# Attention values weighted in four column groups of TensorE, and expert choices sorted so that the first and last expert share one block of rows

### Which function is being tuned?

```python
scores = einsum('bhqd,bhkd->bhqk', q, k) * scale
attn = softmax(scores);  out = einsum('bhqk,bhkd->bhqd', attn, v)      # then out @ w_proj + b_proj
...
logits = gelu(xf @ w_r1 + b_r1) @ w_r2 + b_r2
top_p, top_i = top_k(softmax(logits), 2);  top_p /= top_p.sum(-1)
for _ in range(2):
    ctx = concat([integrated, v])
    shared_ctrl = gelu(ctx @ w_s1 + b_s1) @ w_s2 + b_s2                # 3 x 128: alpha, beta, gate
    ...
    hidden = gelu(ctx_e @ expert_w1[top_i] + b1)                       # for both chosen experts
    ctrl = hidden @ expert_w2[top_i] + expert_b2[top_i]                # 3 x 128 for each choice
    x_r, v_r = inl(ctrl, ...)                                          # weighted with top_p and summed
    integrated = integrated + halt * refined * integration_weight
```

### What does the change do?

The value products change sides: a block of 32 columns of the values (16, and 16 of ones) stands as weights in one of four column groups, and 512 columns of probabilities pass; the four groups are two heads by two halves of the queries. The result, 128 rows by 512, is copied to SBUF and turned back by four 128x128 float32 transposes for each pair of heads. The two choices of a token are sorted by the expert's number, so that expert 0 can only be the first and expert 7 only the second; these two form the last block of hidden rows, and each choice multiplies only its own half of the rows, with the biases laid out in the same halves. The weights of the choices are swapped accordingly, the experts' weights are reordered on the host, and the order strings in MERGE are new (not shown).

```diff
@@ constants
-VC = HD + 2
+VC = 32
+ORDER = (1, 2, 3, 4, 5, 6, 0, 7)
+MB = MC - 1
...
+def some_queries(ap, half):
+    return ap.rearrange("p (t h q) -> p h t q", h=2, q=P)[:, half]
...
+                        rows, e = slice(64 * half, 64 * half + 64), ORDER[2 * m + half]
+                        if m < MB:
+                            sp.dma_start(mask[rows, lane, m], choice_rows[b, :, e, tokens].unsqueeze(0
+                                         ).to_broadcast([64, 2, CH])).then_inc(mask_loaded[lane][m], 16)
+                        else:
+                            sp.dma_start(mask_ends[rows, lane], choice_rows[b, half, e:e + 1, tokens
+                                         ].to_broadcast([64, CH])).then_inc(mask_loaded[lane][m], 16)
...
                 r = slice(64 * pr + 32 * i, 64 * pr + 32 * i + 32)
-                mm(psum[:, XB + i, :], k_all[r, u, k * P:(k + 1) * P], q_less[r, half * 512:(half + 1) * 512],
-                   start=True, stop=True).then_inc(*pe0.one("scores", U, n, i))
-            def weigh(U, n):
-                u, pr, k, half = U // 2, U % 2, n // 2, n % 2
-                pe.wait_ge(*act0.at("exp", U, n, 1))
-                if n == 0:
+                mm(psum[:, XB + i, :].rearrange("p (t q) -> p t q", q=P), k_all[r, u, k * P:(k + 1) * P],
+                   some_queries(q_less[r, :], half), start=True, stop=True).then_inc(*pe0.one("scores", U, n, i))
+            def weigh(U, k):
+                u, pr = U // 2, U % 2
+                pe.wait_ge(*act0.at("exp", U, 2 * k + 1, 1))
+                if k == 0:
                     for c in (u // 2 * 2, u // 2 * 2 + 1):
                         pe.wait_ge(*vec0.at("v", c))
                     if U:
-                        pe.wait_ge(*vec0.at("norm", U - 1))
-                for i in range(2):
-                    for t in range(TB // 2):
-                        at = (i * TB + half * TB // 2 + t) * (HD + 1)
-                        last = mm(psum[:, PVB, at:at + HD + 1],
-                                  probs[:, (U * KEYS + n) % RING, i, t * P:(t + 1) * P],
-                                  v_all[:, u, k, 2 * pr + i, 0:HD + 1],
-                                  start=(n == 0 and i == 0 and t == 0), stop=(k == TB - 1),
-                                  skip_group_check=True)
-                last.then_inc(*pe0.one("weigh", U, n))
+                        pe.wait_ge(*vec0.at("weighed", U - 1))
+                for half in range(2):
+                    for i in range(2):
+                        at = 32 * (2 * half + i)
+                        last = mm(psum[at:at + 32, PVB, :], v_all[:, u, k, 2 * pr + i, :],
+                                  probs[:, (U * KEYS + 2 * k + half) % RING, i, :],
+                                  start=k == 0, stop=k == TB - 1)
+                last.then_inc(*pe0.one("weigh", U, k))
+            def weighed_back(U):
+                n = take("weighed", U)
+                pe.wait_ge(*vec0.at("weighed", U))
+                pe.wait_ge(*vec0.at("ident32"))
+                for t in range(TB // 2):
+                    last = nc.tensor.transpose(psum[:, n, t * P:(t + 1) * P],
+                                               weighed[:, t * P:(t + 1) * P], ident32[:])
+                last.then_inc(*pe0.one("weighed", U))
             def attend():
                 for U in range(PAIRS):
@@ -529,12 +557,16 @@
                         for i in range(2):
                             scores(U, n, i)
                             yield
-                        if n >= 2:
-                            weigh(U, n - 2)
-                            yield
-                    for n in (KEYS - 2, KEYS - 1):
-                        weigh(U, n)
-                        yield
+                        if n % 2 and (U or n > 1):
+                            weigh(*((U, n // 2 - 1) if n > 1 else (U - 1, TB - 1)))
+                            yield
+                        if n == 2 and U:
+                            weighed_back(U - 1)
+                            yield
+                weigh(PAIRS - 1, TB - 1)
+                yield
+                weighed_back(PAIRS - 1)
+                yield
...
-                        products = [("beta", j) for j in range(3)]
-                        products += [(kind, j) for j in range(3)
-                                     for kind in (("alpha", "gate") if it else ("gate",))]
-                        for kind, j in products:
-                            n = take(kind, c, it, j)
+                        def own(kind, j):
                             o = {"alpha": 0, "beta": 1, "gate": 2}[kind] * D
-                            if j == 0:
-                                if kind == "beta":
-                                    pe.wait_ge(*pool0.at("w_lo", 2))
-                                    pe.wait_ge(*pool0.at("gs_lo", c, it))
-                                mm(psum[:, n, :], w_hi[:, S2 + o:S2 + o + P], g16s[lane][:],
-                                   start=True, stop=False)
-                                yield
-                                mm(psum[:, n, :], w_lo[:, S2 + o:S2 + o + P], g16s[lane][:],
-                                   start=False, stop=True).then_inc(*pe0.one(kind, c, it, j))
-                                yield
-                                continue
-                            for m in range(MC):
+                            n = take(kind, c, it, 1) if j == 1 else banks.of(kind, c, it, 2)
+                            for m in range(MB):
                                 if kind == "beta" and j == 1:
                                     if m == 0:
                                         pe.wait_ge(*pool0.at("w_lo", 4))
                                     pe.wait_ge(*vec0.at("masked", c, it, m))
                                 a = W2 + m * 3 * D + o
                                 hi, lo = (hid[:, m, part, j - 1, :] for part in range(2))
-                                mm(psum[:, n, :], w_hi[:, a:a + P], hi, start=m == 0, stop=False)
+                                mm(psum[:, n, :], w_hi[:, a:a + P], hi, start=j == 1 and m == 0, stop=False)
                                 yield
                                 mm(psum[:, n, :], w_hi[:, a:a + P], lo, start=False, stop=False)
                                 yield
-                                mm(psum[:, n, :], w_lo[:, a:a + P], hi, start=False, stop=False)
-                                if m == MC - 1:
-                                    if kind == "beta" and j == 1:
-                                        pe.wait_ge(part_loaded, 96)
-                                        pe.wait_ge(route_loaded[c // 2], 96)
-                                    mm(psum[:, n, :], b2_part[:, j - 1, o:o + P], route[:, tokens],
-                                       start=False, stop=True).then_inc(*pe0.one(kind, c, it, j))
-                                yield
+                                last = mm(psum[:, n, :], w_lo[:, a:a + P], hi, start=False,
+                                          stop=j == 2 and m == MB - 1)
+                                if j == 2 and m == MB - 1:
+                                    last.then_inc(*pe0.one(kind, c, it, 2))
+                                yield
+                        def ends(kind):
+                            o = {"alpha": 0, "beta": 1, "gate": 2}[kind] * D
+                            a = W2 + MB * 3 * D + o
+                            n = (banks.of(kind, c, it, 1), take(kind, c, it, 2))
+                            if kind == "beta":
+                                pe.wait_ge(*vec0.at("masked", c, it, MB))
+                            half = (slice(0, H), slice(H, P))
+                            for w, part in ((w_hi, 0), (w_hi, 1), (w_lo, 0)):
+                                for s in range(2):
+                                    mm(psum[:, n[s], :], w[half[s], a:a + P], hid_ends[half[s], part, :],
+                                       start=s == 1 and w is w_hi and part == 0, stop=False)
+                                yield
+                            if kind == "beta":
+                                pe.wait_ge(part_loaded, 96)
+                                pe.wait_ge(route_loaded[c // 2], 96)
+                            mm(psum[:, n[0], :], b2_part[half[0], o:o + P], route[half[0], tokens],
+                               start=False, stop=True).then_inc(*pe0.one(kind, c, it, 1))
+                            mm(psum[:, n[1], :], b2_part[half[1], o:o + P], route[half[1], tokens],
+                               start=False, stop=False)
+                            yield
+                        def common(kind):
+                            o = {"alpha": 0, "beta": 1, "gate": 2}[kind] * D
+                            n = take(kind, c, it, 0)
+                            if kind == "beta":
+                                pe.wait_ge(*pool0.at("w_lo", 2))
+                                pe.wait_ge(*pool0.at("gs_lo", c, it))
```

(133 more changed lines are left out.)

42 lines of the change are left out of this document (13 added, 29 removed).

### Where does the old version spend its time?

The page is one execution under the profiler, slowest core; times in us unless marked ns, Lnnn a source line. Parts: engine busy times, 40 slices in busy tenths (PEclk is TensorE's granted clock), DMA queues, the critical chain, the costliest instruction groups (busy, mean ns, idle before and its releaser), DMA issues.

```text
span 394.5 us, 6873 instructions
## 1 busy us (share of the span) xinstructions
PE 363.8 (92%) x2523; PEld 155.6 (39%) x2548; DVE 309.0 (78%) x540; ACT 318.7 (81%) x497; POOL 129.7 (33%) x124
## 2 busy tenths in 40 slices
PE   0399799999999999999999999999999999999985
PEld 0243123544334334444443434444434344444443
DVE  4568898999988879899999997999977830263934
ACT  1557746877899999778789999869889988788893
POOL 2354787101026950002200777202312683002000
PEclk9999779999999999999999999999999999999998
DMA  8000352000000000003050000000000000000001
GB/s 291 3 5 0 103 174 58 2 2 3 0 0 2 1 2 0 6 12 109 1 161 36 19 1 28 2 1 28 2 0 2 0 0 2 2 0 2 0 2 54
DMA packets 8400, 10.99 MB, mean 28 GB/s; under 512 B 1528, under 2 KB 5968, under 8 KB 8368
## 3 DMA queue, kind: packets, MB, share of 16 engines
q1 hardware_dynamic: 7920, 10.18, 8.0%
q10 hardware_dynamic: 448, 0.38, 0.3%
HBM read 9.39 MB, written 1.13 MB: 27 GB/s over the span
## 4 chain that ended last, share of the span: by engine, by line
PE 70%; ACT 12%; DVE 9%; issue 4%; DMA 3%; POOL 2%; SPq 0%; DVEq 0%; ACTq 0%; POOLq 0%
PE psum L505 8%; PE psum L602 8%; PE psum L606 7%; PE psum L491 7%; PE psum L604 7%; PE psum L519 6%; ACT L685 5%; PE psum L575 4%; ACT probs L770 4%; PE psum L620 3%; PE psum L632 3%; DVE hid L1100 2%; DVE half_max L1042 2%; PE psum L624 2%; PE psum L639 2%
## 5 line engine op out<-in xcount | busy, mean ns | idle before, releaser
L1042 DVE TENSOR_REDUCE half_max<-psum 128x1 f32<-128x512 f32 x256 | 165.4, 684 | 25.3 <-PE psum L491 24.3
L770 ACT ACTIVATE probs<-psum 128x512 f16<-128x512 f32 x256 | 139.1, 597 | 35.2 <-PE psum L505 27.4
L685 ACT ACT_TABLE_LOAD x60 | 77.0, 1283 | 3.8 <-issue 2.8
L491 PE MATMUL psum<-k_all,q_all 32*128 32x512 f16 x256 | 65.3, 397 | 3.9 <-DVE half_max L1042 3.3
L505 PE MATMUL psum<-q_less,k_all 32*128 32x512 f16 x256 | 60.5, 383 | 2.5 <-ACT probs L770 1.5
L602 PE MATMUL psum<-hid,w_hi 128*128 128x512 f16 x160 | 61.2, 382 | 1.4 <-DVE hid L1100 0.3
L604 PE MATMUL psum<-hid,w_hi 128*128 128x512 f16 x160 | 60.9, 381 | 0.0
L606 PE MATMUL psum<-hid,w_lo 128*128 128x512 f16 x160 | 60.8, 380 | 0.0
L1306 POOL CAST g<-g 128x512 f16<-128x512 f32 x32 | 21.4, 670 | 95.0 <-ACT g L789 89.6
L519 PEld LDWEIGHTS psum<-v_all,probs 128*128 128x128 f16 x1024 | 39.3, 96 | 31.4 <-issue 15.6
L1310 POOL TENSOR_TENSOR g<-g,g 128x512 f16<-128x512 f32 x32 | 43.7, 1367 | 2.2
(11 more groups left out here) (150 smaller groups left out, 475.7 us busy)
## 6 DMA issues: line engine op xcount, KB each, us to landing
mask<-choice_rows SPq DMA_DIRECT2D x32, 128.0 KB, 3.6
route_w<-weight_rows SPq DMA_DIRECT2D x4, 512.0 KB, 3.8
beta<-in_w SPq DMA_DIRECT2D x1, 768.0 KB, 6.5
out<-cur SPq DMA_DIRECT2D x3, 256.0 KB, 2.0
x_tok<-in_x SPq DMA_DIRECT2D x2, 256.0 KB, 4.5
alpha<-in_w SPq DMA_DIRECT2D x1, 512.0 KB, 7.3
w<-in_w SPq DMA_DIRECT2D x1, 384.0 KB, 7.7
w<-in_w ACTq DMA_DIRECT2D x1, 336.0 KB, 4.3
```

The lines of the kernel that those rows point to most:

```text
L491: mm(psum[:, MAXB + i, :], q_all[r, u, t * P:(t + 1) * P], k_all[r, u, half * 512:(half + 1) * 512], start=True, stop=True).then_inc(*pe0. ...
L685: nc.scalar.add_instruction(mybir.InstLoadActFuncSet(name=nc.get_next_instruction_name(), act_func_set_id=sets[0], engine=mybir.EngineType ...
L770: nc.scalar.activation(probs[:, slot, i, :], psum[:, XB + i, :], ACT.Exp, scale=HD ** -0.5).then_inc(*act0.one("exp", U, n, i))
L1042: V.tensor_reduce(half_max[:, pr, n // 2, i, n % 2:n % 2 + 1], psum[:, MAXB + i, :], AXX, ALU.max).then_inc(*vec0.one("max", U, n, i))
```

### What were the times without the change?

| what | value |
|---|---|
| median time | 396.11 us |
| the profiled execution, its span | 396.46 us, 394.5 us |
| PE busy | 363.8 us (92%), 2523 instructions |
| ACT busy | 318.7 us (81%), 77.0 of it in 60 table loads |
| DVE busy | 309.0 us (78%) |
| POOL busy | 129.7 us (33%) |
| chain that ended last | PE 70%, ACT 12%, DVE 9%, issue 4%, DMA 3% |
| weighted values (L519): products, weight loads | 1024 of 128x17, 44.2 us; 1024 of 128x128, 39.3 us |
| routed control products (L602, L604, L606) | 160 each, 61.2, 60.9 and 60.8 us |
| masking (L1100), one of 128x2048 on DVE | 1263 ns, 32 of them |
| maximum (L1042), one of 128x512 on DVE | 684 ns, 256 of them |

### Faster or slower?

Run time went up by 1.3%.

The changed kernel takes 401.52 us (median of four runs, 399.45 to 402.37) against 396.01 us for the kernel before: a ratio of 1.013 with a 95% interval of 1.0083 to 1.0177. It is slower by some 5.5 us; 379 us was forecast.

What follows compares the result with a forecast made beforehand. TensorE was taken to bound the kernel where the change acts, with other engines close. It loses 10 - 5 + 17.6, about 23 us, of which some 17 reach the time: 379 us predicted, range 367 to 394.

Steps and rivals of the forecast that it cites:

- TensorE was to lose about 23 us: TensorE's whole work: 10 us saved on weighted values, less 5 for turns, plus 17.6 from control products, about 23 us.
- nearly full in stretches: ScalarE and VectorE nearly full in stretches, so the time gets some 17 of TensorE's 23 us, mostly at the long end.
- TensorE bounds the kernel: Where the change acts, TensorE's records fill 39.67 of 40 us (250 to 290) and 39.31 of 40 (320 to 360).
- The four column groups run side by side: Weighted values: four 512-column products per key block side by side, about 0.25 us a block, 16 us in all, from 26.
- the forecast's strongest way to a slower kernel: Column groups run one after another: 0.88 us a block for 0.41, 30 us more, time about 413 us; slower 0.13.
- 5 us that were to come from the weighted values: Value products on TensorE: 10 us saved by column groups, against 5 us taken for the turns.
- the turns back: 32 float32 turns of 128 columns on TensorE, at most 0.25 us each, up to 8 us; 5 taken.
- The halves of the rows run in pairs: 20 routed pairs of control products: 26 full slots become 18 and four row-half pairs; 80 slots of 0.22 us, 17.6 us.
- VectorE gains as much as it loses: VectorE: eight 512-column copies added, some 5 us; half of eight masking products lost, as much; a few small routing operations added.

### Why was the prediction wrong?

The main cause: the change also replaced the order of the work on every engine, and the kernel with the new order is slower by more than the packed products save, in good part because TensorE's clock falls to half speed more often. With the products of the kernel before put back into the new order the kernel took 415.35 us, against 396.14 us for the kernel before: 19.2 us for the new order, with the sorting of the choices, the regrouped queries and the values weighed once for each key block in it. The packings took 13.8 us of that back (415.35 to 401.52), which leaves the 5.5 us by which the change is slower.

The step that failed is a silent one. By the forecast TensorE was to lose about 23 us, and 17 of them were given to the time, because ScalarE and VectorE "are nearly full in stretches". Nothing was put down for a lower clock, for changes of the tile shape or for the new order, as if this were as good as the old one. The order strings stand in the code only as letters, and nothing was worked out from them. The work did go: taken from start to start at the pace of the full clock, TensorE's products need 22 us less in the trace of the changed kernel (12 for the values and 17 for the halves, against 3.5 for the turns and 3.5 for score products that run side by side less often). But 32 us more at half speed cost it up to 16 us, 81 more changes of shape 8 us, and waits some 2 us. That is an estimate from the two traces; it adds up to 4 us, and the span grew by 4.4 (394.5 to 398.9).

- *What makes the new order slow: TensorE's clock above all, by estimate.* In the kernel with the old products and the new order the granted clock was 0.95 over 412.3 us, in the kernel before 0.984 over 394.5: 41.2 us at half speed against 12.6. These 28.6 us cost from some 9 us (0.3 us for each, as where 16 added products kept the clock up) to 14 us (half of it, were TensorE never to wait). Another 2.4 us go to score products that run side by side less often (296 starts for 285, at 0.22 us); the rest of the 19.2 us was not taken apart. Of the four new falls of the changed kernel, near 75, 174, 246 and 375 us, the last three come with the old products too. They come where the new order has runs of score products with hardly a full product of the experts between them; before, three or four followed each set. But a run alone is not enough: one at 199 us brings no fall, nor does one at 73 us with the old products. With 16 full products put into such runs two of the four falls went, and the work around them ran 2.7 and 1.9 us faster although it was more. The Trainium skill (TensorE: Matmul & The Clock Gate, What's actually happening) says that the array's clock is gated by how busy the engine has been; the records bear out the two levels, though ahead of the fall at 174 us TensorE's records filled 94% of 9 us (8.45).

- *TensorE bounds the kernel: right.* Its busy share is 93%, and the time follows what happens on it. ScalarE even lost 6 table loads (60 to 54) and 5 us, and the kernel is slower all the same.

- *The four column groups run side by side: right; the forecast's strongest way to a slower kernel, that they run in turn, did not come.* Four end within 0.40 us. But of 5 us that were to come from the weighted values (10 saved, 5 for the turns back), at most some 2 came: with the values put back as before the changed kernel took 403.40 us, 1.9 more, which is not clear of noise. The term left out is the change of tile shape, 0.1 us each time. The column groups are a third shape between score products and full products, and without them the trace has 41 changes fewer (401 for 442), 4 us. The turns were sized right: 32 of 278 ns, 5.0 us busy.

- *The halves of the rows run in pairs: right, but the 17.6 us (80 slots of 0.22 us) were mis-sized: 9.0 us.* With these products over all rows the changed kernel took 410.51 us. There the clock was 0.958 over 408.7 us, 34.3 us at half speed, against 44.7 in the changed kernel; so part of what the pairs save is lost to a lower clock (some 3 to 5 us by the prices above); the fall near 75 us is gone with full rows. That fits products which, packed, leave fewer slots of expert work between the score products, but it was not tried by itself. Changes of shape take another 2 us (424 for 442).

- *VectorE gains as much as it loses (eight copies against half of eight masking products): about right*, 312.3 us busy against 309.0.

What stays open: which property of a stretch makes the clock fall. Ahead of 174 us one added full product for each step of the attention did not hold it, nor did two, where TensorE waited 2 us for VectorE in between. The strings of the order were not tried apart from the rest that the change left in the kernel. And whether an order exists in which the packings keep their 13.8 us without the falls was not found: dealing the experts' products out anew in TensorE's order alone made 407.16 us, with 6.4 us of new waits for VectorE and ScalarE.

### What carries over to other kernels?

Where a fixed order interleaves streams, a change of products is also a change of order: put the old products into the new order, and you see how much of the time comes with the order. Read the granted clock before the busy share; a TensorE that is hardly ever idle can be at half speed, and the stretch ahead of each fall shows what it had to do. A packed product is priced with the change of tile shape on either side of it.

### What did the runs show of the hardware?

- A change of the tile shape in the array costs about 0.1 us: 308 to 322 ns from start to start of products of 512 columns in place of 216 ns, for row groups of 32 and 64 and column groups of 32 alike.
- The clock fell to half while TensorE's records left hardly a gap: between 165 and 174 us of the changed kernel they fill 8.45 of 9 us, and in the kernel with the old products in the new order 8.87 of 9.
- Four products of 512 columns in four column groups of 32 end within 0.40 us, where one full product takes 0.38 to 0.39 in its record.
